# Gathers of the relation sums: a wait for the third gather of the group ahead in place of a wait for the whole group two ahead

## The diff under test

The gathers of the relation sums (not those of the first layer) get another order of waits, `paced`. Each group but the first waits, before it starts, until the third gather of the group just ahead has landed; third gathers have a semaphore of their own. The landing of all of the group ahead is awaited, and reported, after the second gather of the next group; before, it was awaited two groups later, ahead of the first gather.

```diff
-def gather_blocks(nc, pool, common, turn, esrc, table, rows, ring, release):
+def gather_blocks(nc, pool, common, turn, esrc, table, rows, ring, release, paced=False):
     landed, flights = common.landed, common.flights
     past = [turn * 16 * sum(group_size(g) for g in range(n, BLOCK_GROUPS, FLIGHT)) for n in range(FLIGHT)]
+    MARK = GROUP - 2
+    third, marked = flights[FLIGHT - 1], past[FLIGHT - 1]
+    used, before, each = (FLIGHT - 1, 1, GROUP - 1) if paced else (FLIGHT, BEFORE, GROUP)
+    assert group_size(BLOCK_GROUPS - 1) > MARK
 
     def await_group(g):
-        n = g % FLIGHT
-        pool.wait_ge(flights[n], past[n] + 16 * (GROUP * (g // FLIGHT) + group_size(g)))
+        n = g % used
+        pool.wait_ge(flights[n], past[n] + 16 * (each * (g // used) + group_size(g) - (GROUP - each)))
         pool.sem_inc(landed, 1)
 
     for g in range(BLOCK_GROUPS):
-        if g >= BEFORE:
-            await_group(g - BEFORE)
+        if paced and g:
+            pool.wait_ge(third, marked + 16 * g)
+        if not paced and g >= before:
+            await_group(g - before)
         release(g)
-        for b in range(g * GROUP, g * GROUP + group_size(g)):
+        for k in range(group_size(g)):
+            b = g * GROUP + k
             pool.indirect_dma_start(rows[:, b % ring, 0:D], None, table,
                                     bass.IndirectOffsetOnAxis(ap=esrc[:, b:b + 1].bitcast(U32), axis=0)
-                                    ).then_inc(flights[g % FLIGHT], 16)
-    for g in range(BLOCK_GROUPS - BEFORE, BLOCK_GROUPS):
+                                    ).then_inc(third if paced and k == MARK else flights[g % used], 16)
+            if paced and g and k == 1:
+                await_group(g - 1)
+    if paced:
+        pool.wait_ge(third, marked + 16 * BLOCK_GROUPS)
+    for g in range(BLOCK_GROUPS - before, BLOCK_GROUPS):
         await_group(g)
...
-            gather_blocks(nc, pool, common, 1, esrc, table, rows, RING_T, release)
+            gather_blocks(nc, pool, common, 1, esrc, table, rows, RING_T, release, paced=True)
```

## The computation

```python
def _L1_gnn_ref(h, src, dst, rel_type, norm, bases, w_comp):
    weight = jnp.einsum('rb,bio->rio', w_comp, bases)
    xw = jnp.einsum('ni,rio->nro', h, weight)
    msg = xw[src, rel_type] * norm
    out = jax.ops.segment_sum(msg, dst, num_segments=h.shape[0])
    return jax.nn.relu(out)
x = x + _L1_gnn_ref(_layernorm(x, axis=-1), src, dst, edge_type_32, edge_weight1, L1_gnn_bases, L1_gnn_w_comp)
```

## Where the time went without the edit

| what | value |
|---|---|
| time, median of 3 runs | 2116.36 us (2115.86 to 2117.02) |
| time of the profiled execution | 2112.48 us |
| its span | 2110.7 us |
| busy over the span: PE, DVE, POOL, ACT | 1591.3, 1281.4, 1076.2, 693.5 us |
| gathers of the relation sums (L473, `edge_rows`) | x391, 377.4 us busy |
| copies of the relation sums (L2078, ACT) | x592, 194.8 us busy, 324.6 us idle before them |
| first and last of these gathers | start at 1186.25 and at 1704.28 us |

### Profiler output for the unedited kernel

The page is one execution under the profiler, slowest core; times in us unless marked ns, Lnnn a source line. Parts: engine busy times, 40 slices in busy tenths (PEclk is TensorE's granted clock), DMA queues, the critical chain, the costliest instruction groups (busy, mean ns, idle before and its releaser), DMA issues. The chain is left out here.

```text
span 2110.7 us, 32747 instructions
## 1 busy us (share of the span) xinstructions
PE 1591.3 (75%) x8780; PEld 1294.1 (61%) x8781; DVE 1281.4 (61%) x3720; ACT 693.5 (33%) x1569; POOL 1076.2 (51%) x1102
## 2 busy tenths in 40 slices
PE   1876678777769999999355366667676679996997
PEld 1444355555547777777244366566676668884776
DVE  7887888888876212222268577778787841326325
ACT  1011256776723222323045443333333320002231
POOL 1777667777714666666650477767777720000000
PEclk9988678898989999999777788978888889998999
DMA  5233334444432322322154445444545442421001
GB/s 171 83 89 109 87 110 126 127 131 122 124 100 8 87 82 77 97 75 82 46 141 142 144 141 157 146 148 141 160 143 156 142 155 100 154 86 45 1 0 61
DMA packets 164898, 226.82 MB, mean 107 GB/s; under 512 B 35636, under 2 KB 123990, under 8 KB 161942
## 3 DMA queue, kind: packets, MB, share of 16 engines
q0 software_dynamic: 47392, 105.58, 18.4%
q1 hardware_dynamic: 114048, 115.99, 17.5%
q10 hardware_dynamic: 3318, 3.59, 0.5%
HBM read 172.48 MB, written 105.03 MB: 131 GB/s over the span
## 5 line engine op out<-in xcount | busy, mean ns | idle before, releaser
L2090 PE MATMUL part<-coef,held 128*128 128x128 f32 x2368 | 349.9, 317 | 197.5 <-ACT held L2078 162.7
L473 POOL DMA_INDIRECT shared_space<-xn_table,edge_source x391 | 400.4, 1024 | 186.4 <-issue 106.1
L473 POOL DMA_INDIRECT edge_rows<-xn_table,edge_source x391 | 377.4, 965 | 222.9 <-issue 98.4
L2090 PEld LDWEIGHTS part<-coef,held 128*128 128x128 f32 x2368 | 336.9, 231 | 210.6 <-issue 125.8
L2112 DVE SCALAR_TENSOR_TENSOR window_sums<-window_sums,fine_keep,part 128x256 f32 x592 | 282.7, 478 | 127.6 <-PE part L2090 116.9
L763 PE MATMUL part<-shared_space,hot 128*128 x832 | 277.1, 472 | 98.1 <-DVE shared_space L1148 86.5
L1488 POOL DMA_INDIRECT gall<-attention_table,attention_source x256 | 244.4, 955 | 123.5 <-issue 56.5
L2078 ACT ACTIVATE held<-edge_rows 128x256 f32 x592 | 194.8, 404 | 324.6 <-POOLq L466 295.3
L763 PEld LDWEIGHTS part<-shared_space,hot 128*128 128x128 f32 x832 | 170.5, 228 | 156.6 <-issue 135.5
L1148 DVE TENSOR_TENSOR shared_space<-shared_space,part 128x257 f32 x416 | 174.6, 420 | 68.7 <-DVE shared_space L1148 20.3
L2099 DVE SCALAR_TENSOR_TENSOR coef<-iota,fine_target,slot_coefs 128x128 f32<-128x128 f32 x592 | 203.8, 346 | 6.8 <-PEq L1284 6.8
(11 more groups left out here) (466 smaller groups left out, 1993.0 us busy)
## 6 DMA issues: line engine op xcount, KB each, us to landing
basis_sums<-window_sums SPq DMA_DIRECT2D x74, 1024.0 KB
z<-basis_sums SPq DMA_DIRECT2D x21, 1024.0 KB, 4.8
expert_rows<-ys SPq DMA_DIRECT2D x20, 640.0 KB, 3.5
shared_space<-expert_rows SPq DMA_DIRECT2D x25, 512.0 KB, 6.8
W<-in_L_ffn_W SPq DMA_DIRECT2D x20, 512.0 KB, 4.6
gall<-attention_digits SPq DMA_DIRECT2D x32, 256.0 KB, 3.5
xn_table<-shared_space SPq DMA_DIRECT2D x10, 640.0 KB, 4.0
shared_space<-xn_table,edge_source POOLq DMA_INDIRECT x391
```

The costliest lines, as they stand in the source:

```text
L473: pool.indirect_dma_start(rows[:, b % ring, 0:D], None, table, bass.IndirectOffsetOnAxis(ap=esrc[:, b:b + 1].bitcast(U32), axis=0)).then_i ...
L2090: mm = nc.tensor.matmul(part[n][:, c * P:(c + 1) * P], held[n][:, c * P:(c + 1) * P], coef[n][:, :, :].rearrange("p b w -> p (b w)"), star ...
```

## A guess before measuring

The prediction took GpSimd's gathers to set the end, so that their delay is paid in full. Its terms, 39 + 30 + 12 - 2, made about +79 us: forecast 2195 us, range 2128 to 2255.

## Timing with the edit

New time over old: 1.0689, so slower.

The changed kernel takes 2261.69 us, the median of 8 runs (2259.79 to 2267.11), against 2116.39 us of 8 runs before: 1.0689 times as long, 95% interval 1.0677 to 1.07, or 145.3 us more. The span of the profiled execution grew from 2110.7 to 2258.5 us, by 147.8 us.

What follows compares the result with a forecast made beforehand.

Steps and rivals of the forecast that it cites:

- That GpSimd's gathers set the end, and a delay is paid in full: Where the change acts: gathers at 1.25 us each set the end, ScalarE idles 290.3 us behind GpSimd, delays count fully.
- An ordinary stall of 0.4 us in each of 97 groups, 39 us: At each group's start: waiting for the third gather, begun 2.5 us earlier, stalls GpSimd 0.4 us, 39 us over 97 groups.
- 1.2 us more under each of 25 stores, 30 us: Groups during a 1 MB store of sums: slower landing adds about 1.2 us for each of 25 stores, 30 us.
- 1 us more for each of 12 register loads, 12 us: Every eighth group: its register load now starts after the new wait, perhaps 1 us more in each of 12, 12 us.
- At most 2.5 us given back at the end: End of the stage: the earlier report gives back at most 2.5 us, as steady copies can't outrun the gathers.
- The other side, that landing is just in time and gathers get shorter: Rival at group starts: nothing stalls, gathers fall from 965 to 946 ns, 7 us less, 2109 us; faster given 0.11.

## Review

### Why the direction was right and the size too small

The main cause. The new wait puts a gather's whole landing, and the restart of GpSimd behind it, into the row of gathers that sets the stage's end. A group may not start before the third gather of the group ahead has landed, 2.75 us after that gather's start, and its own first gather starts 0.80 us after that: 3.55 us where the unhindered row needs 2.50 us, a loss of 1.05 us in every ordinary group, more under a store or a register load. With the wait alone the kernel took 2251.8 us, with the new place of the report alone 2139.59 us, with both 2261.69 us, against 2113.94 to 2116.39 us before. When the wait asked for the second gather, with 3.75 us of slack, the ordinary groups lost nothing and the kernel took 2161.03 us.

- **That GpSimd's gathers set the end, and a delay is paid in full.** Right. Idle time before the gathers grew by 149.4 us (222.9 to 372.3), and the span by 147.8 us. TensorE waited longer ahead of its products (299.7 us in all, 197.5 before), and its granted clock, which moved between its two levels, had a mean of 0.77 of full speed over the stage (0.83 before), with 343 ns for a product (317 before). The end still followed the last gather by 405.0 us (406.4 before).
- **An ordinary stall of 0.4 us in each of 97 groups, 39 us.** This is the step that failed, too small by a factor of 2.6: the median is 1.03 us, and 97 x 1.03 makes 100 us. I had read landing from the data, which end 2.3 to 2.6 us after a gather's start, against a slack of 2.5 us, so that 0.4 us left only 0.3 to 0.6 us for all that follows the data. It takes 1.15 us. The last semaphore event of a landing comes 2.75 us after the start, 0.35 us behind the last data (2.40 us; medians of 71 third gathers with no store near). And the next gather starts 0.80 us after that event, because the wait is not held by the gather: it stands in a short instruction ahead of it, together with the wait for the copied buffers. With the wait for the copied buffers and its register loads moved ahead, the gather itself holds the wait for the landing, and the restart fell to 0.26 us, the ordinary head's loss to 0.50 us, and the kernel to 2191.24 us. It is the instruction that costs, and not the second wait in it: with the report alone moved, the report's instruction has one wait, and the next gather still started 0.77 us after the landing.
- **1.2 us more under each of 25 stores, 30 us.** Right in size: 25 such groups lost 57.5 us at their heads, 31.8 us more than 25 x 1.03. Landing there took 4.22 us (median of 23).
- **1 us more for each of 12 register loads, 12 us.** A guess that came out right: these heads lost 44.2 us and 19.3 before, and 44.2 - 19.3 - 12 x 1.03 leaves 12.5 us. The load does start after the wait, as said: 3.2 us from landing to the next start.
- **At most 2.5 us given back at the end.** Right: 1.4 us.
- **The other side, that landing is just in time and gathers get shorter.** It did not happen: a gather took 962 ns (965 before), and landing was as long as before.

With each term as the trace has it, the sum is 100 + 31.8 + 12.5 - 1.4, about 143 us, of 145.3 measured.

On landing, the Trainium skill's page "DMA: Bandwidth & Descriptors", section "Anatomy of one DMA — SWDGE (gpsimd) path", gives a fit of about 2.0 us plus the bytes over 436,000 per us for one DMA issued by GpSimd. For the 128 KB of a gather that makes 2.30 us as an estimate from the page; the trace has 2.75 us from the gather's start, and the trace decides. The page puts most of the fixed part behind the last byte, in the receipt of the write; this trace has 1.65 us ahead of the first data and 0.35 us behind the last, so here it differs. The page also says that a wait on a semaphore is held by the issuing engine's sequencer before dispatch, and that agrees with the trace: the gather behind the wait starts only after the landing's last event.

What a store costs depends on when it runs. Where its traffic began up to 1.1 us ahead of the awaited gather and ended over 2.5 us after that gather's start, landing took 4.32 us (median), in the changed kernel and with the wait for the copied buffers moved ahead. In the latter, 8 more stores began 0.10 to 0.95 us after the awaited gather's start, and landing took 4.9 to 5.1 us, so the groups under a store gained nothing there. With the wait alone, the traffic of the median store ended 1.0 us after the gather's start already, landing took 3.0 us (median), and these heads lost 28.2 us instead of 57.5.

Open: what sets the moment of a store against the gathers. The wait alone was one run, so the 10 us between it and the whole change are not secured.

### What to carry to other kernels

Price a new wait in a row of issues as landing to its last semaphore event, plus the restart behind the wait, less the time since the awaited DMA started. Here that is 2.75 + 0.80 - 2.50 us, and one issue more of slack (3.75 us) brings it to zero in the ordinary groups. Put every other wait, report and register load ahead of the wait that ends last, so that the issuing instruction itself holds that wait: that alone took the changed kernel from 2261.69 to 2191.24 us.

### What the runs showed of the hardware

A gather that itself held the wait for a landing started 0.26 us after the landing's last event. A gather behind a short instruction that held this wait started 0.80 us after it, 0.54 us later. The changed kernel's own trace shows both: in its second to fourth groups, which have no wait for copied buffers, the gather holds the wait; later an instruction ahead of it does. Its timeline at the head of the fourth group, and of the sixth, the first ordinary one of the later kind:

```profile
1206.42 0.94 POOL L480 DMA_INDIRECT edge_rows<-xn_table,edge_source  x1 [0.77 <-DMA edge_rows<-xn_table,edge_source]
...
1222.26 0.94 POOL L480 DMA_INDIRECT edge_rows<-xn_table,edge_source  x1 [1.31 <-DMA edge_rows<-xn_table,edge_source]
```

The difference of the two gaps, 1.31 - 0.77 us, is again 0.54 us. What else the instruction holds made little difference: with one wait and a report in it, the next gather started 0.77 us after the landing in all 27 long waits of the kernel with the report alone moved. A second such instruction behind the first added 0.10 us (0.90 us, with the wait alone). In the kernel before, such instructions cost nothing in the ordinary groups (gaps of 0.30 us), since they were done while an earlier gather still ran.
